# The recurrent stage with its input part projected into the gates' banks for eight steps, and labels and running sums made beside the steps

**Trace summary.** One profiled execution on the slowest core, in us unless ns is written; L12 is line 12 of the kernel. 1 busy time (PEld: TensorE's weight loads), 2 busy tenths in 40 slices (PEclk: granted clock), 3 DMA queues, 4 the chain that ended last, 5 costly groups with the idle time before them and its releaser, 6 DMA issues. The chain is left out here.

```text
span 5252.7 us, 85443 instructions
## 1 busy us (share of the span) xinstructions
PE 3989.4 (76%) x25676; PEld 2594.7 (49%) x25676; DVE 2903.6 (55%) x11051; ACT 2054.0 (39%) x5166; POOL 1688.2 (32%) x1901
## 2 busy tenths in 40 slices
PE   3999978888888539999886765549847477773995
PEld 1333337777777313333365555437636254442663
DVE  5666644444444766666577856612277545453444
ACT  1666643333333005666532255424346333332321
POOL 3445410000000024454263103545431423334444
PEclk9999975555555559999998987779979788886997
DMA  4333339000000013333100022134441000001445
GB/s 130 108 103 110 103 156 399 0 0 0 0 0 0 0 59 112 103 109 111 36 0 1 0 73 65 34 95 150 123 136 64 1 5 13 13 13 37 127 128 159
DMA packets 237330, 378.21 MB, mean 72 GB/s; under 512 B 24832, under 2 KB 157056, under 8 KB 228672
## 3 DMA queue, kind: packets, MB, share of 16 engines
q1 hardware_dynamic: 218688, 337.44, 20.3%
q0 software_dynamic: 18432, 38.31, 2.1%
HBM read 210.70 MB, written 164.95 MB: 72 GB/s over the span
## 5 line engine op out<-in xcount | busy, mean ns | idle before, releaser
L1427 DVE CUSTOM_DVE_ANT_0 mha_seen<-mha_score,mha_mask 128x512 f32<-128x512 f32 x1024 | 686.9, 689 | 454.4 <-PE mha_score L1198 451.1
L1330 ACT ACTIVATE mha_prob<-mha_turned 128x512 f32<-128x512 f32 x1024 | 609.0, 601 | 489.4 <-PE mha_turned L1209 459.4
L1198 PE MATMUL mha_score<-mha_k_rows,mha_q_rows 96*128 96x512 bf16 x1024 | 397.9, 391 | 56.1 <-DMA mha_k_rows<-split_rows 27.9
L3247 POOL DMA_INDIRECT expert_rows<-expert_y,expert_target x320 | 306.3, 957 | 369.3 <-DVE expert_y L3393 155.3
L1208 PE MATMUL mha_turned<-mha_maskT,core_ident_bf 128*128 128x512 bf16 x1024 | 392.8, 384 | 3.8 <-ACT mha_prob L1330 3.5
L1209 PE MATMUL mha_turned<-mha_q_rows,mha_k_rows 99*128 99x512 bf16 x1024 | 390.8, 382 | 0.0
L1582 PE MATMUL lstm_gates<-lstm_h_part,lstm_w_part 128*128 128x16 f16 x4608 | 271.7, 179 | 125.5 <-DVE lstm_h_part L1744 125.4
L1582 PEld LDWEIGHTS lstm_gates<-lstm_h_part,lstm_w_part 128*128 128x128 f16 x4608 | 232.5, 109 | 212.5 <-DVE lstm_h_part L1744 166.1
L1575 PE MATMUL lstm_gates<-lstm_xg,core_ident 128*128 128x48 f32 x1024 | 327.9, 420 | 0.7 <-ACT lstm_xg L1650 0.7
L1532 POOL TENSOR_TENSOR core_mid<-lstm_hist,lstm_per_unit 128x256 f32 x32 | 23.5, 733 | 944.9 <-DVE lstm_hist L1745 944.9
L1736 DVE SCALAR_TENSOR_TENSOR lstm_prod<-lstm_act 128x32 f32<-128x32 f32 x512 | 98.6, 193 | 366.0 <-ACT lstm_act L1656 366.0
(11 more groups left out here) (553 smaller groups left out, 9361.7 us busy)
## 6 DMA issues: line engine op xcount, KB each, us to landing
routed_rows<-lstm_blank SPq DMA_DIRECT2D x66, 1056.0 KB, 27.0
core_params<-adj SPq DMA_DIRECT2D x32, 1024.0 KB, 5.7
gat_adj_raw<-adj SPq DMA_DIRECT2D x32, 1024.0 KB, 5.4
mha_q_rows<-split_rows SPq DMA_DIRECT2D x64, 384.0 KB, 4.4
mha_k_rows<-split_rows SPq DMA_DIRECT2D x64, 384.0 KB, 5.3
expert_x<-routed_rows SPq DMA_DIRECT2D x80, 264.0 KB
expert_w<-weights SPq DMA_DIRECT2D x80, 256.0 KB
combine_pair<-expert_rows SPq DMA_DIRECT2D x32, 512.0 KB, 4.8
```

The costliest lines, as they stand in the source:

```text
L1198: pe.matmul(score[n % 2][:, :], rows[0][s][0:ROWS, h, t * P:(t + 1) * P], rows[1][s][0:ROWS, h, :], start=True, stop=True).then_inc(S["sco ...
L1330: act.activation(prob[:, n % RING, :], turned[n % 2][:, :], ACT.Exp, scale=-1.0).then_inc(S["prob_ready"], 1)
L1427: dve.tensor_tensor_reduce(seen[n % 2][:, :], score[n % 2][:, :], mask[1 - s][:, t, :], 1.0, 3e38, ALU.add, ALU.min, low[g][:, t, j:j + 1] ...
L3247: pool.indirect_dma_start(out=core.y_rows[NUMBER][:, :], out_offset=bass.IndirectOffsetOnAxis(ap=target[q][:, t:t + 1], axis=0), in_=y_buf ...
```

**Old kernel.**

| what | value |
|---|---|
| median of the runs | 5250.52 us |
| the profiled execution's own time | 5254.46 us |
| its span in the profile | 5252.7 us |
| mean granted TensorE clock of the span | 0.804 |
| granted clock, 1650 to 1750 us (loop) | 0.50, which is 1.2 GHz |
| granted clock, 1770 to 1890 us (tail) | 0.59 to 0.67 |
| VectorE busy, 1870 to 1890 us (tail) | 17.32 of 20 us |
| VectorE busy, 1890 to 1910 us (tail) | 17.40 of 20 us |
| a comparison of 128x512 from PSUM on VectorE, line 1771 | 751 ns |
| the sum with x, 128x512, line 1792 | 691 ns |
| row statistics, one of 64, line 1797; their merging, line 1804 | 278 ns; 153 ns |

**Task.**

```python
def step(carry, xp):                       # x_proj = x @ W_ih.T + b_ih + b_hh
    h, c = carry
    gates = xp + h @ W_hh.T
    i, f, g, o = jnp.split(gates, 4, axis=-1)
    c = jax.nn.sigmoid(f) * c + jax.nn.sigmoid(i) * jnp.tanh(g)
    h = jax.nn.sigmoid(o) * jnp.tanh(c)
    return ((h, c), h)
...
logits = jnp.einsum('bth,lh->btl', lstm_out, W_lin) + b_lin          # two labels
g = jax.lax.stop_gradient(jnp.argmax(logits, axis=-1).astype(lstm_out.dtype))[..., None]
w = g * lstm_out
inc = jnp.cumsum(w, axis=1)
prefix = inc - w
suffix = inc[:, -1:, :] - inc
return 2.0 * lstm_out + prefix * fw_att + suffix * bw_att
```

**Modification.** A chunk is eight steps instead of 16. The weights and the bias of the input part are scaled beforehand; the bias is cut into three bf16 parts, and two bf16 matmuls of 12 rows put it into the two gate banks for eight steps. Four f32 matmuls of 128 columns, one in each of the next four steps, add the input part to the same banks, where the products with h are accumulated too. The seeds, the projection's banks and ScalarE's copies are gone. In the loop, from step 64 on, TensorE makes four label matmuls per 16 steps for a part of four graphs x 64 steps, and VectorE makes one of a part's seven operations (labels, gating, scan, sums) behind a step. The four last parts are done after the loop. Then each graph is copied with its last bias by ScalarE, transposed, and added to x. VectorE's extra copies of x and of the statistics are gone.

```diff
-    C = 16
+    C = 8
     CB = C * B
     CHUNKS = N // C
+    BLOCK = 64
+    PART = 4 * BLOCK
+    PARTS = B * N // PART
+    LAG = 4
+    STEPS = 7
...
+        x_and_sums = m.sb("x_and_sums", [P, LAG * PART + N * B])
+        xT = x_and_sums[:, LAG * PART:]
+        hT = core.mid[:, :, :, :].rearrange("p b t d -> p (b t d)")
+        h_blocks = hT.rearrange("p (k b t) -> p k b t", b=B, t=BLOCK)
...
+            pool.memset(x_and_sums[:, 0:LAG * PART], 0.0).then_inc(S["pad_set"], 1)
...
-            def project(c, n):
-
-                pe.wait_ge(S["xg_ready"], 4 * c + n + 1)
+            def bias(s):
+                pe.matmul(gates[s][:, 0:3 * CB], bias_rows[:, :], hot[:, 0:3, :].rearrange("p g c -> p (g c)"), start=True, stop=False)
+                pe.matmul(out_gates[s][:, 0:CB], bias_rows[:, :], hot[:, 3, :], start=True, stop=False)
+            def project(c, s, n):
                 g = GATE[n]
...
+                out = gates[s][:, (n - 1) * CB:n * CB] if n else out_gates[s][:, 0:CB]
+                pe.matmul(out, w_in[:, g * P:(g + 1) * P], columns(c * CB, CB), start=False, stop=n in (0, 3))
+            def product(w, n, s, t, part, stop=False):
                 g = GATE[n]
-                out = gates[t % 2][:, (n - 1) * B:n * B] if n else out_gates[t % 2][:, 0:B]
-                return pe.matmul(out, w[:, g * P:(g + 1) * P], h_part[:, part, :], start=False, stop=(part == 1 and n in (0, 3)))
-
-            def recur(step, t):
+                out = gates[s][:, (n - 1) * CB + t * B:(n - 1) * CB + (t + 1) * B] if n else out_gates[s][:, t * B:(t + 1) * B]
+                return pe.matmul(out, w[:, g * P:(g + 1) * P], h_part[:, part, :], start=False, stop=stop, skip_group_check=True)
+            def recur(step, s, t):
                 pe.wait_ge(S["hi_ready"], step + 1)
                 for w in w_part:
                     for n in (1, 2, 3, 0):
-                        product(w, n, t, 0)
+                        product(w, n, s, t, 0)
                 pe.wait_ge(S["low_ready"], step + 1)
                 for n in (1, 2, 3):
-                    last = product(w_part[0], n, t, 1)
+                    last = product(w_part[0], n, s, t, 1, n == 3)
                 last.then_inc(S["gates_done"], 1)
...
+                product(w_part[0], 0, s, t, 1, True).then_inc(S["og_done"], 1)
+            def label(u, i, half, bank=None):
+                bank = logit if bank is None else bank
+                cut = slice(half * PART // 2, (half + 1) * PART // 2)
+                out = bank[:, i * PART + cut.start:i * PART + cut.stop]
+                return pe.matmul(out, w_lin[:, i, :], hT[:, bass.ds(u * PART + cut.start, PART // 2)], start=True, stop=True)
+            def sixteen(it, u, last=False):
+                for s in range(2):
+                    c = it * 2 + s
+                    for t in range(C):
+                        recur(c * C + t, s, t)
+                        if not (last and s):
+                            if t == 0:
+                                bias(1 - s)
+                            elif t <= 4:
+                                project(c + 1, 1 - s, t % 4)
+                        if u is None:
+                            continue
+                        if s == 0 and t == 5:
+                            pe.wait_ge(S["hist_saved"], it * 2 + 2)
+                            if not isinstance(u, int) or u:
+                                pe.wait_ge(S["labelled"], u * STEPS + 2 - STEPS)
+                        if s == 0 and t >= 5:
+                            label(u, (t - 5) // 2, (t - 5) % 2)
+                        elif s == 1 and t == 5:
+                            label(u, 1, 1).then_inc(S["logits_done"], 1)
+            pe.wait_ge(S["bias_set"], 1)
+            bias(0)
+            for n in (1, 2, 3, 0):
+                project(0, 0, n)
             pe.wait_ge(S["w_parts"], 2)
...
+            with pe.Fori(0, LAG) as it:
+                sixteen(it, None)
+            sixteen(LAG, 0)
+            with pe.Fori(LAG + 1, PARTS - 1) as it:
+                sixteen(it, it - LAG)
+            sixteen(PARTS - 1, PARTS - 1 - LAG, last=True)
...
             pe.wait_ge(S["hist_saved"], CHUNKS + 2)
...
+            for i, bank in enumerate((gates[0], gates[1], out_gates[0], out_gates[1])):
+                for label_of in range(2):
+                    for half in range(2):
+                        last = label(PARTS - LAG + i, label_of, half, bank)
+                last.then_inc(S["logits_done"], 1)
+            for b in range(B):
+                pe.wait_ge(S["out_ready"], b + 1)
+                if b >= 2:
+                    pe.wait_ge(S["added"], b - 1)
+                for t in range(T):
+                    last = pe.transpose(tpose[b % 2][:, t * P:(t + 1) * P], outT[b % 2][:, t * P:(t + 1) * P], core.ident[:, :])
+                last.then_inc(S["out_in_psum"], 1)
...
+            def step(g, s, t):
                 act.wait_ge(S["gates_done"], g + 1)
-                act.activation(act5[:, 1:4, :], gates[t % 2][:, 0:3 * B].rearrange("p (g b) -> p g b", b=B), ACT.Tanh, scale=1.0 / UNIT)\
-                    .then_inc(S["tanh_ready"], 1)
+                act.activation(act5[:, 1:4, :], gates[s][:, 0:3 * CB].rearrange("p (g c) -> p g c", g=3)[:, :, t * B:(t + 1) * B],
+                               ACT.Tanh, scale=1.0 / UNIT).then_inc(S["tanh_ready"], 1)
                 act.wait_ge(S["og_done"], g + 1)
-                act.activation(act5[:, 0, :], out_gates[t % 2][:, 0:B], ACT.Tanh, scale=1.0 / UNIT).then_inc(S["og_ready"], 1)
+                act.activation(act5[:, 0, :], out_gates[s][:, t * B:(t + 1) * B], ACT.Tanh, scale=1.0 / UNIT).then_inc(S["og_ready"], 1)
                 act.wait_ge(S["c_ready"], g + 1)
                 act.activation(tanh_c[:, :], act5[:, 4, :], ACT.Tanh, scale=0.5).then_inc(S["tc_ready"], 1)
...
+            with act.Fori(0, CHUNKS // 2) as it:
                 for s in range(2):
-                    chunk(it * 2 + s, s, False)
-            chunk(CHUNKS - 2, 0, False)
-            chunk(CHUNKS - 1, 1, True)
+                    for t in range(C):
+                        step((it * 2 + s) * C + t, s, t)
+            act.wait_ge(S["behind_set"], 1)
+            for b in range(B):
+                act.wait_ge(S["labelled"], STEPS * PARTS)
+                if b >= 2:
+                    act.wait_ge(S["out_in_psum"], b - 1)
+                act.activation(outT[b % 2][:, :].rearrange("p (k t) -> p k t", t=BLOCK), h_blocks[:, :, b, :], ACT.Identity,
+                               bias=behind[:, b:b + 1]).then_inc(S["out_ready"], 1)
...
+            setup.step(dve.tensor_reduce(which[:, :], core.ident[0:12, 0:12].rearrange("p (q g) -> p g q", g=4), axis=AX.X, op=ALU.add))
+            for g in range(4):
+                half = HALF[GATE.index(g)]
+                setup.step(dve.tensor_scalar(w_in[:, g * P:(g + 1) * P], par("w_ih")[:, g * P:(g + 1) * P], half * UNIT, None, ALU.mult))
+            setup.settle()
+            setup.step(dve.tensor_scalar(gate_bias[:, 0:2], gate_bias[:, 0:2], 0.5 * UNIT, None, ALU.mult))
+            setup.step(dve.tensor_scalar(gate_bias[:, 2:3], gate_bias[:, 2:3], UNIT, None, ALU.mult))
+            setup.step(dve.tensor_scalar(gate_bias[:, 3:4], gate_bias[:, 3:4], 0.5 * UNIT, None, ALU.mult))
+            setup.step(dve.tensor_copy(hot[:, :, :], which[:, :].unsqueeze(2).broadcast_to([12, 4, CB])))
+            rest = gate_bias
+            for i in range(3):
+                setup.settle()
+                setup.step(dve.tensor_copy(bias_cut[:, :], rest[:, :]))
+                setup.settle()
+                dve.tensor_copy(bias_parts[:, 4 * i:4 * i + 4], bias_cut[:, :]).then_inc(S["bias_cut"], 1)
+                if i < 2:
+                    dve.wait_ge(S["bias_cut"], i + 1)
+                    setup.step(dve.tensor_tensor(bias_rest[:, :], rest[:, :], bias_parts[:, 4 * i:4 * i + 4], ALU.subtract))
+                    rest = bias_rest
...
+            def mark(u, n, i=0, bank=None, base=None):
+                bank = logit if bank is None else bank
+                base = u * STEPS if base is None else base
+                own, low, gate = columns(u * PART, PART, hT), logit0[i][:, :], gated[i][:, :]
+                before, sums = columns(u * PART, PART, x_and_sums), columns(u * PART + LAG * PART, PART, x_and_sums)
+                each = lambda ap: ap.rearrange("p (b t) -> p b t", t=BLOCK)
+                if n == 0:
+                    dve.wait_ge(S["logits_done"], u + 1)
+                    ins = dve.tensor_scalar(low, bank[:, 0:PART], par("b_lin")[:, 0:1], None, ALU.add)
+                elif n == 1:
+                    ins = dve.scalar_tensor_tensor(gate, bank[:, PART:2 * PART], par("b_lin")[:, 1:2], low, ALU.add, ALU.is_gt)
+                elif n == 2:
+                    ins = dve.scalar_tensor_tensor(gate, gate, 0.5, own, ALU.mult, ALU.mult)
+                elif n == 3:
```

(135 more changed lines are left out.)

69 lines of the change are left out of this document (4 added, 65 removed).

**Predicted.** The prediction took one dependency chain of 512 recurrent steps to bound the changed stretch. From 5250.5 us it took 40 off the loop and 99 off the tail, added 5 for setup: about 5116, forecast 5114, range 5070 to 5160 us.

**After the run.** Run time went down by 3.3%.

The changed kernel takes 5076.99 us (median of 8 runs, 5073.75 to 5088.47); the kernel before, beside it, 5250.93 us (5245.29 to 5261.43). The ratio is 0.9669, with a 95% interval of 0.9659 to 0.968: 174 us saved, where the forecast of 5114 us meant 136 and the prediction's sum (40 + 99 - 5) 134. The profile after is of a further execution, of 5089.02 us, just above the slowest of these eight, with a span of 5087.2 us.

The account below looks back on a forecast made before the run.

Parts of the forecast that it names:

- Steps with a projection are the loop's loss: Recurrent loop: the 59 us over 1.75 to 1.76 us per step come from steps carrying a 256-column projection, 0.70 us each.
- the prediction's free 1.2 us: TensorE in a loop step: 1.2 us free, enough for two bias matmuls or one 128-column f32 matmul.
- Removing the seeds buys nothing by itself: Loop step: seeds end about 0.3 us before TensorE is wanted again, so they are hidden and removal alone gains nothing.
- A loss to spills and loop turns of about 20 us, so 40 off the loop: Loop of 956.5 us, near 898 without long steps: only the scan spills; with some loss, 40 us saved.
- The tail at 62 us: After the loop: remaining parts and 16 graphs take 62 us with waits instead of 161, so 99 us saved.
- The setup at 5 us: Before the loop: scaled weights and a chain of small bias operations add 5 us.
- The way to a slower kernel: Loop: label work misses the gaps, 416 steps pay 0.6 us each, ending near 5345 us; chance of slower 0.03.

**Why the prediction was right, and where its terms were off.**

The direction, the two places and the order of their sizes were right, and the measured 5077 us lies in the range of 5070 to 5160, but near its low end: 174 us were saved where the sum said 134. The misses all went one way: in the profiles the loop gave 20 us more than its term of 40, the tail 16 more than its 99, and the setup cost 1.4 less than its 5.

- **Main cause of the outcome.** Two thirds of the gain are the tail, one third the loop. The tail fell from 161.5 to 46.8 us, 115 us: 73 of them because the labels and running sums of 28 of the 32 parts (four graphs x 64 steps each) are made by VectorE and TensorE in time that they had free beside the steps (with all of them put back behind the loop, the kernel took 5150.84 instead of 5076.99 us, and its loop was only 1.0 us shorter), the other 42 because VectorE has less to do per graph (with the label work all put back behind the loop it is busy 111.7 us in the tail where it was 138.1) and waits less (7.9 us where it was 23.2). The loop fell from 956.5 to 896.6 us, 60 us, because no step now holds more TensorE work than its gap takes: 14 steps of 16 take 1.75 us and two 1.78, where four in 16 had been 2.21 to 2.30.
- **Steps with a projection are the loop's loss: right.** The prediction read 59 us over the chain's own 1.755 x 511 and laid them on the 256-column projections. Four steps in 16 show them. But it took a projection for 0.70 us, the mean of one record of the group, where each f32 matmul is two records: the projection held TensorE for 1.06 us beside the seeds' 0.81, and the gap takes 1.36 measured in the same way (the prediction's free 1.2 us, for which it showed no row, was near). Likewise it halved 0.70 to 0.35 us for a 128-column matmul, which holds TensorE for about 0.64. The fit came out right because the margin was wide, not because the sizes were.
- **"Removing the seeds buys nothing by itself": wrong, the one step whose mechanism failed.** The seeds are the two f32 matmuls with the identity that put the input part into each step's bank. It was read from a step without a projection, where the seeds end 0.3 us before TensorE is wanted. With the seeds of the kernel before made light and all else kept, its loop fell to 895.8 us and the kernel to 5193.28 us, the full 60 us. Put back as dead work into the changed kernel, they cost it 15.9 us of loop. They were hidden in 12 steps of 16 and in the way in four. The forecast did not suffer from it, by luck: the change takes out the seeds and cuts the projections in two at once.
- **A loss to spills and loop turns of about 20 us, so 40 off the loop: mis-sized.** A 256-column operation takes 484 ns and not half of 751, the scan 691 and not half of 1224, since part of a duration doesn't shrink with the columns; even so they fitted into the idle time before the next step. Only two steps of 16 became 0.02 to 0.03 us longer, that with the scan among them. All the label work cost the loop 1.0 us (one execution each with and without it). The Trainium skill, page "VectorE: DVE Perf Modes", section on the TRN2 errata, gives (N + 151)/0.96 ns for an f32 tensor_tensor addition of N columns, measured there at 512 and 2048. The trace agrees at 512: 691 by the formula, 692 for the tensor_tensor operations of the tail before, the gating among them. An estimate by it for 256 columns is 424 ns, where halving 692 makes 346; the gating operation after, by now a scalar_tensor_tensor with a constant, took 425. The operations of 256 columns with a scalar per partition took 484, which the formula does not give.
- **ScalarE's copies**, which the prediction did not name, were worth 3.5 us: with them cut to 16 columns the loop took 953.0 us.
- **The tail at 62 us: mis-sized, measured 46.8.** The four last parts and the rest of one came to 16.0 us against 15. The 16 graphs came to 31 us against 42: one takes 1.76 us, not 2.6, since records overlap. Four statistics of 278 ns take 0.86 us, not 1.11, and the four mergings of 153 ns take 0.38, not 0.61, and VectorE waits for other engines only at the first two graphs, 2.1 us in all. The Trainium skill, page "Perfetto Trace Analysis", section "Optimizing Scalar/DVE Operations", says that the write-acknowledgement half of an operation's overhead overlaps the next instruction; these rows agree in that the records do overlap: a new statistic starts about every 0.19 us ((0.86 - 0.278)/3).
- **The setup at 5 us: about right.** The loop begins 3.6 us later. VectorE's first work on x begins 6.6 us later (758.4 for 751.8). From the last copy of the transposed x to the first products it is 3.5 us and not 6.5, since the first projections go to the gates' banks and ScalarE copies nothing between; so 3.0 us come back.
- **The way to a slower kernel** that the prediction named supposed 13 of 16 steps 0.6 us too long. The longest filling work shows 0.78 us on TensorE, where the gap is 1.33, and 0.69 on VectorE, where the scan left no idle time and made its step 0.03 us longer.

**What to carry to other kernels.**

In a loop bound by a chain, add up all that an engine does between two of its turns in the chain and compare the sum with the gap, in the fullest kind of step and not in the one that happens to be on the screen; work that is hidden in most steps can cost in the rest. Work that fits is nearly free: here 73 us of tail went into gaps for 1 us. Cut such work into pieces that fit, count how many records one operation makes, and for a train of operations take the distance between starts, not the mean duration, and never half a duration for half the columns.

**What the runs showed of the hardware.**

- An f32 matmul shows as two weight loads and two matmul records. At a granted clock of 1.2 GHz, one of 256 columns held TensorE 1.06 us and one of 128 columns about 0.64, so 3.3 ns for each further column ((1.06 - 0.64)/128); two of 48 and 16 columns, 64 together, still held it 0.81 us: few columns don't make it cheap.
- VectorE's scan costs about 2.1 ns for each further column ((1224 - 691)/256), a scalar_tensor_tensor with a scalar per partition about 1.0 ((751 - 484)/256).
- A short f32 operation on VectorE occupies it for less than its record: statistics of 278 ns follow each other at about 0.19 us.
